# Moving the attention product of a graph aggregation from GpSimd to ScalarE

## The chip, the cores and the metric

The kernel runs on one core of a Trainium2 chip. The metric is the time of one execution on the device in microseconds, the median of several runs. Before the change it is 2922.18 us (three runs, 2920.59 to 2925.79).

## What is computed

The program is a small two-layer tower: token embedding, attention, a graph attention step that gates experts, a second attention, a second set of experts. The change lies in the graph attention step alone. Of the reference, cut to that:

```python
h = (x_flat @ W_gat).reshape(M, HEADS, NUM_EXPERTS)      # 4 heads x 4
a_src = (h * att_src).sum(-1)
a_dst = (h * att_dst).sum(-1)
e = jax.nn.leaky_relu(a_src[src] + a_dst[dst], negative_slope=0.2)
e_max = jax.ops.segment_max(e, dst, num_segments=M)
ee = jnp.exp(e - e_max[dst])
denom = jax.ops.segment_sum(ee, dst, num_segments=M)
alpha = ee / (denom[dst] + 1e-16)
msg = h[src] * alpha[:, :, None]
agg = jax.ops.segment_sum(msg, dst, num_segments=M)
```

There are 262144 edges, sorted by destination before this step; each looks up the 16 numbers of its source's `h`.

## The kernel before, in words

`aggregate` (L1638 on) lays the edges out as 128 partitions x 2048 columns and works through them at two grains.

**Groups** (`g`, 128 of them, 16 columns each). A group is looked up by matmul. SP loads its codes (L1684) onto all partitions. From the codes VectorE makes two of three one-hot tables (`compare`, L1780) and ScalarE the third, in two passes: a square (`apart`, L1744), then a ReLU (`together`, L1750). TensorE multiplies them with the table, 144 matmuls into one of two PSUM tiles (`look_up`, L1695). VectorE picks each edge's row out of PSUM with 12 predicated copies (`take`, L1792) into `got`, whose innermost 16 elements are the features of an edge. `hot` and PSUM are double-buffered: lookup `g` needs both kinds of one-hot of `g`, and `take(g-2)`.

**Blocks** (`b`, 16 of them, 8 groups or 128 columns each, four in a ring in `got`). When a block is full, GpSimd multiplies its rows with the attention weights `att` into `product`, in two halves (L1731). Then VectorE's `edge_step(b, n)` does the rest in eight steps, one to each group that it serves meanwhile: step 0 waits for the product and reduces it to scores (L1805 on), step 1 scans for the running maximum, step 2 makes the exponents, ScalarE takes Exp (L1767), step 3 multiplies the rows in `got` by the weights in place (L1831), and steps 4 to 7 each run five scans along the columns into `rows` (L1842). ScalarE's queue then stores `rows` (L1738).

VectorE's order in iteration `g` is `compare(g+1)`, the edge steps due, `take(g)`. ScalarE's is `apart(g+2)`, `together(g+1)`, then a store or an Exp if one is due. Which step is due is set by one function:

```python
def edges_at(b):

    return max(EDGES_AT + (PER_BLOCK - 1) * b, PER_BLOCK * (b + 1) + 2)
```

So blocks 0 to 10 begin seven groups apart (20, 27, ... 90), and step 7 of one block falls into the same iteration as step 0 of the next; blocks 11 to 15 begin eight apart (98, ... 130). GpSimd's halves are held back by a count of VectorE's compares (`hot_ready`), so that they run in iterations `edges_at(b) - 2` and `edges_at(b) - 1`: beside steps 5 and 6 of the block before for those seven apart, beside steps 6 and 7 for the others. At the head, around group 17, VectorE also spreads `dst_rows` along the columns with long scans (`spread_step`), and TensorE waits for parts of that.

Of the kernel before, what the change touches and what calls it, by code (L numbers as in the profile page):

```python
# [10 lines left out]
ACT = mybir.ActivationFunctionType  # L11
AX = mybir.AxisListType

P = 128
# [7 lines left out]
GF = GH * GE  # L22
# [7 lines left out]
class Stage(ExitStack):  # L30
# [9 lines left out]
    def sb(self, name, shape, dt=F32):  # L40
        return self.enter_context(self.nc.sbuf_tensor(self.tag + name, shape, dt))
# [463 lines left out]
SPLITS, GROUPS, SLOTS = 3, 3, 6  # L505
# [3 lines left out]
COL_GROUPS = COLS // GC  # L509
# [1113 lines left out]
EB = 128  # L1623
EDGE_BLOCKS = COLS // EB
PER_BLOCK = EB // GC
STEPS_B = 34


RING, AHEAD = 4, 3
# [3 lines left out]
def edges_at(b):  # L1633

    return max(EDGES_AT + (PER_BLOCK - 1) * b, PER_BLOCK * (b + 1) + 2)


def aggregate(nc, c, w, code_row, masks, table, not_first, minus_low, has_none, heads, start_i, start_rows, slot_rows, last_rows):  # L1638

    with Stage(nc, c) as ctx:  # L1640
# [7 lines left out]
        att = sb("att", [P, GF])  # L1648
        got = sb("got", [P, RING, EB, GF])
        dst_rows = sb("dst_rows", [P, COLS, GH])  # L1650
        pair, begin = sb("pair", [P, 2, GH]), sb("begin", [P, GH])
        product = sb("product", [P, EB, GF])
# [11 lines left out]
        loaded, hot_ready, looked_up, slots_taken, taken, multiplied, step, ask, told, rows_ready, setup, squared, hot_by_act = (  # L1664
            ctx.sem(s) for s in
            ("loaded", "hot_ready", "looked_up", "slots_taken", "taken", "multiplied", "step", "ask", "told", "rows_ready", "setup", "squared", "hot_by_act"))
# [4 lines left out]
        with nc.Block() as block:  # L1671

            @block.sync
            def _(sp):
                sp.dma_start(att[:, :], on_every_partition(w["att_src"], GF)).then_inc(loaded, 16)
                groups = code_row.rearrange("(g n) -> g n", n=GC * P)
                for g in range(COL_GROUPS):
                    if g >= AHEAD:
                        sp.wait_ge(hot_ready, (GROUPS - 1) * (g - AHEAD + 1))
                        sp.wait_ge(squared, g - AHEAD + 1)  # L1680
                    if g == SCAN_AT + 2:
                        sp.wait_ge(sent, 16 * TILES)
                        sp.dma_start(dst_rows[:, :, :], start_rows.rearrange("(p c) f -> p c f", p=P)).then_inc(rows_in, 16)
                    sp.dma_start(code[:, g % AHEAD], groups[g:g + 1, :].to_broadcast([P, GC * P])).then_inc(code_in[g % AHEAD], 16)  # L1684
# [33 lines left out]
            @block.gpsimd  # L1718
            def _(pool):
                for t in range(TILES):  # L1720
                    nc.gpsimd.indirect_dma_start(start_rows, bass.IndirectOffsetOnAxis(ap=start_i[:, t:t + 1], axis=0),  # L1721
                                                 heads[:, t], None, bounds_check=EDGES - 1, oob_is_err=False).then_inc(sent, 16)
                pool.wait_ge(loaded, 16)
                for b in range(EDGE_BLOCKS):
                    pool.wait_ge(taken, 2 + (b + 1) * PER_BLOCK)
                    if b:
                        pool.wait_ge(step, b * STEPS_B - STEPS_B + 1)
                    for j in range(2):
                        part = slice(j * EB // 2, (j + 1) * EB // 2)
                        pool.wait_ge(hot_ready, (GROUPS - 1) * min(edges_at(b) + j, COL_GROUPS))  # L1730
                        nc.gpsimd.tensor_tensor(product[:, part], got[:, b % RING, part], att[:, :].unsqueeze(1).to_broadcast([P, EB // 2, GF]),  # L1731
                                                ALU.mult).then_inc(multiplied, 1)

            @block.scalar
            def _(act):
                def store(b):
                    act.wait_ge(rows_ready, b + 1)
                    act.dma_start(slot_rows.rearrange("(p c) f -> p c f", p=P)[:, b * EB:(b + 1) * EB], rows[:, b % 2]).then_inc(stored[b % 2], 16)  # L1738

                def apart(g):  # L1740
                    act.wait_ge(code_in[g % AHEAD], 16 * (g // AHEAD + 1))
                    if g >= 2:
                        act.wait_ge(hot_by_act, g - 1)
                    nc.scalar.activation(square[:, g % 2], code[:, g % AHEAD], ACT.Square, bias=minus_name[:, 0:1]).then_inc(squared, 1)  # L1744

                def together(g):
                    act.wait_ge(squared, g + 1)
                    if g >= 2:
                        act.wait_ge(looked_up, g - 1)
                    nc.scalar.activation(hot[:, g % 2, GROUPS - 1], square[:, g % 2], ACT.Relu, scale=-1.0, bias=c.ones[:, 0:1]).then_inc(hot_by_act, 1)  # L1750

                act.wait_ge(setup, GROUPS)
                apart(0)
                apart(1)
                together(0)
                for g in range(edges_at(EDGE_BLOCKS - 1) + PER_BLOCK + 1):
                    if g + 2 < COL_GROUPS:
                        apart(g + 2)
                    if g + 1 < COL_GROUPS:
                        together(g + 1)  # L1760
                    for b in range(EDGE_BLOCKS):
                        if g == edges_at(b) + PER_BLOCK:
                            store(b)
                    for b in range(EDGE_BLOCKS):
                        if g == edges_at(b) + 2:
                            act.wait_ge(ask, b + 1)
                            nc.scalar.activation(weight[:, :, :, :], ex[:, :, :, :], ACT.Exp).then_inc(told, 1)  # L1767
                for half in range(2):
                    act.wait_ge(stored[half], 16 * EDGE_BLOCKS // 2)

            @block.vector
            def _(dve):
# [9 lines left out]
                def take(g):  # L1782
                    b, at = g // PER_BLOCK, g % PER_BLOCK * GC
                    dve.wait_ge(looked_up, g + 1)
                    if b >= RING and at == 0:
                        dve.wait_ge(multiplied, 2 * (b - RING + 1))
                    HC = GC // 2
                    for k in range(SLOTS):
                        for s in range(2):
                            if k:  # L1790
                                dve.wait_ge(slots_taken, g * 2 * (SLOTS - 1) + 2 * k - 1 + s)
                            last = v.copy_predicated(got[:, b % RING, at + s * HC:at + (s + 1) * HC],  # L1792
                                                     masks[:, k, g * GC + s * HC:g * GC + (s + 1) * HC].unsqueeze(2).to_broadcast([P, HC, GF]),
                                                     row_ps[g % 2][:, s * HC:(s + 1) * HC, k * GF:(k + 1) * GF])
                            if k < SLOTS - 1:
                                last.then_inc(slots_taken, 1)
                    dve.wait_ge(slots_taken, (g + 1) * 2 * (SLOTS - 1))
                    last.then_inc(taken, 1)

                def edge_step(b, n, done):  # L1800
                    half, cols = b % 2, slice(b * EB, (b + 1) * EB)
                    g = got[:, b % RING]
                    if n == 0:
                        dve.wait_ge(multiplied, 2 * (b + 1))
                        done.add(v.tensor_reduce(head[:, :, :], product[:, :, :].rearrange("p c (h e) -> p c h e", h=GH), AX.X, ALU.add))  # L1805
                        if b:
                            done.add(v.tensor_copy(peak[:, half, :, 0:1], peak[:, 1 - half, :, EB:EB + 1]))
# [73 lines left out]
                for g in range(edges_at(EDGE_BLOCKS - 1) + PER_BLOCK):  # L1881
                    if g + 1 < COL_GROUPS:
                        compare(g + 1)
                    if SCAN_AT - 1 <= g <= TURN_AT:
                        spread_step(g - SCAN_AT)
                    for b in range(EDGE_BLOCKS):
                        n = g - edges_at(b)
                        if n == 0:
                            done = Done(step, b * STEPS_B)
                        if 0 <= n < PER_BLOCK:  # L1890
                            edge_step(b, n, done)
                    if g < COL_GROUPS:
                        take(g)
# [703 lines left out]
```

## Time and profile before

| what | value |
|---|---|
| median of three runs | 2922.18 us |
| the profiled execution | 2922.97 us, of it 2921.2 us span |
| aggregation in the span | 1205 us (first lookup) to 2147 us (last scan) |
| busy over the whole span | PE 2275.8, DVE 2246.4, ACT 1286.9, POOL 437.6 us |
| `L1695` lookups, PE | 18432 matmuls, 821.8 us |
| `L1842` scans, DVE | 240 of the kind that reads `got`, 149.9 us, mean 735 ns, median 530 ns, longest 2647 ns |
| `L1731` products, POOL | 32, 83.3 us, mean 2605 ns |

Busy shares over the whole span mix stages with different limits. The aggregation is read by itself: by windows of time, by who waits for whom, and by the timeline of one block, in which each engine's instructions stand in order of their start. The timeline merges neighbours of one kind into one row with a count; its second column is then the time that all of them took. Lines such as L1842 are lines of the kernel before; below the change everything stands one line further on, and `apart` and `together` ten lines earlier.

### The profile page before, as it was taken

The page shows a single profiled execution, that of the slowest core. Times are in us where ns is not written, and L with a number is a line of the kernel's source. Part 1 is how long each engine was busy: PE and PEld are TensorE (multiplying, and loading weights), DVE is VectorE, ACT ScalarE, POOL GpSimd, SP SyncE. Part 2 cuts the span into 40 slices and gives each one's busy share as a digit, 9 for nine tenths or more (in the row PEclk, how much of TensorE's full clock was granted, in tenths as well). Part 3 has the DMA queues.
Part 4 walks back from the last instruction along what each step waited for, and adds up shares of the span by engine and source line. Part 5 has one row for each costly group of instructions (what it writes and reads, how often), then busy time and mean ns, then how long its engine had stood idle before and what let it go on. Part 6 is the DMA issues. An engine that isn't in the chain of part 4 may idle for free. (4 is left out here: it accounts for less than half of the span.)

```text
span 2921.2 us, 63066 instructions
## 1 busy us (share of the span) xinstructions
PE 2275.8 (78%) x25655; PEld 1795.6 (61%) x25655; DVE 2246.4 (77%) x4534; ACT 1286.9 (44%) x1812; POOL 437.6 (15%) x464
## 2 busy tenths in 40 slices
PE   2787899277885558796989898999938949996678
PEld 1455578266774334796989898899926624332555
DVE  3899999988877258469999999999953852666478
ACT  0343479266772002554655555565514321334233
POOL 0000000000004600541101001010044400100046
PEclk9999999588996678897999999999958965998589
DMA  2888920000003100331232323223230000000000
GB/s 79 253 279 281 294 73 1 0 1 1 1 1 114 24 0 1 95 132 58 100 115 96 112 97 112 94 103 120 79 111 7 1 1 0 0 0 0 0 9 29
DMA packets 78590, 209.87 MB, mean 72 GB/s; under 512 B 22598, under 2 KB 40390, under 8 KB 74696
## 3 DMA queue, kind: packets, MB, share of 16 engines
q1 hardware_dynamic: 70024, 180.27, 19.2%
q10 hardware_dynamic: 2304, 25.17, 2.1%
q0 software_dynamic: 6144, 3.03, 0.7%
q8 instruction: 54, 0.88, 0.1%
q14 instruction: 64, 0.52, 0.1%
HBM read 170.24 MB, written 38.14 MB: 71 GB/s over the span
## 5 line engine op out<-in xcount | busy, mean ns | idle before, releaser
L1695 PE MATMUL s_row_ps<-s_table,s_hot 128*128 128x96 bf16 x18432 | 821.8, 210 | 89.1 <-DVE s_hot L1780 67.2
L1695 PEld LDWEIGHTS s_row_ps<-s_table,s_hot 128*128 128x128 bf16 x18432 | 817.2, 100 | 93.7 <-issue 71.1
L272 PE MATMUL s_dist_ps<-s_gap,s_pick 128*128 128x256 f32 x2048 | 498.8, 396 | 20.2 <-ACT s_gap L288 20.2
L288 ACT ACTIVATE s_gap<-s_query,s_negkey 128x256 f32<-128x256 f32 x1024 | 429.7, 503 | 143.1 <-PE s_dist_ps L272 132.3
L272 PEld LDWEIGHTS s_dist_ps<-s_gap,s_pick 128*128 128x128 f32 x2048 | 387.9, 195 | 128.3 <-ACT s_gap L288 55.3
L1792 DVE COPY_PREDICATED s_got<-s_masks,s_row_ps 128x128 f32<-128x128 uint8 x1536 | 317.1, 302 | 69.9 <-PE s_row_ps L1695 68.6
L1750 ACT ACTIVATE s_hot<-s_square,ones 128x2048 bf16<-128x2048 bf16 x128 | 255.9, 1999 | 184.1 <-PE s_row_ps L1695 183.9
L1744 ACT ACTIVATE s_square<-s_code,s_minus_name 128x2048 bf16<-128x2048 f16 x128 | 256.0, 2000 | 100.4 <-DMA s_code<-code_row 86.2
L1731 POOL TENSOR_TENSOR s_product<-s_got,s_att 128x1024 f32<-128x1024 f32 x32 | 83.3, 2605 | 760.7 <-DVE s_hot L1780 720.0
L1780 DVE TENSOR_SCALAR s_hot<-s_code,s_code_name 128x2048 bf16<-128x2048 f16 x256 | 181.9, 759 | 5.6 <-DMA s_code<-code_row 5.6
L673 DVE SCALAR_TENSOR_TENSOR s_kept<-s_hi,s_half_p,s_row_ps 128x1024 f16<-128x1024 uint8 x128 | 163.3, 1276 | 0.0
L1842 DVE TENSOR_TENSOR_SCAN s_rows<-s_weight,s_rows,s_got 128x128 f32<-128x128 f32 x240 | 149.9, 735 | 0.0
L700 PE MATMUL s_row_ps<-s_hot,s_table 128*64 128x512 f16 x512 | 81.9, 399 | 62.6 <-DVE s_hot L666 60.9
L961 POOL IOTA s_node_i<- 128x8192 int32 x1 | 7.2, 7163 | 820.4 <-POOLq L1582 820.4
L765 DVE TENSOR_TENSOR s_sorted_keys<-s_cols 128x512 f32<-128x512 f32 x150 | 104.7, 698 | 19.0 <-ACT s_cols L870 18.8
L666 DVE TENSOR_SCALAR s_hot<-s_lo,part_f 128x2048 f16<-128x2048 f16 x128 | 96.2, 752 | 24.6 <-DMA s_lo<-lo_row 23.1
L766 DVE TENSOR_TENSOR s_sorted_keys<-s_cols 128x512 f32<-128x512 f32 x150 | 104.7, 698 | 0.0
L2346 ACT ACTIVATE s_e<-s_s_ps,s_peak 128x1024 f32<-128x1024 f32 (+3 forms) x64 | 53.3, 833 | 110.9 <-DVE s_peak L2418 110.9
L2386 PE MATMUL s_o_ps<-s_e,s_value 128*64 128x512 f32 (+3 forms) x208 | 89.1, 543 | 13.2 <-DVE s_value L2425 10.4
L1721 POOL DMA_INDIRECT start_rows<-s_heads,s_start_i x64 | 66.3, 1037 | 200.0 <-POOLq L1132 180.8
L2375 PE MATMUL s_s_ps<-s_q,s_key 64*128 (+3 forms) x208 | 93.6, 564 | 2.3 <-POOL s_key L2330 2.3
L2016 PEld LDWEIGHTS s_y_ps<-s_w_sb,s_hid 128*128 128x128 f32 x512 | 70.4, 202 | 39.6 <-issue 27.8
(454 smaller groups left out, 3193.5 us busy)
## 6 DMA issues: line engine op xcount, KB each, us to landing
s_lo<-lo_row SPq DMA_DIRECT2D x128, 512.0 KB, 5.6
s_code<-code_row SPq DMA_DIRECT2D x128, 512.0 KB
slot_rows<-s_rows ACTq DMA_DIRECT2D x16, 1536.0 KB, 5.3
s_hi<-hi_row SPq DMA_DIRECT2D x256, 64.0 KB, 4.0
s_words_i<-in_tokens SPq DMA_DIRECT2D x1, 4096.0 KB, 11.8
start_rows<-s_got SPq DMA_DIRECT2D x4, 1024.0 KB, 7.7
s_dst_rows<-start_rows SPq DMA_DIRECT2D x1, 4096.0 KB, 12.5
s_x_t<-x_rows SPq DMA_DIRECT2D x1, 4096.0 KB, 13.8
```

What stands on the lines that cost most here:

```text
L272: nc.tensor.matmul(self.dist_ps[row % 2][:, :], self.pick[:, HALF - 1 - u:3 * HALF - 1 - u], self.gap[:, n % self.AHEAD], start=False, sto ...
L288: self.nc.scalar.activation(self.gap[:, n % self.AHEAD], self.query[:, row // 4], ACT.Relu, bias=self.negkey[:, n:n + 1]).then_inc(self.ga ...
L666: v.tensor_scalar(hot[:, g % 2], lo[:, g % 4], c.part_f[:, 0:1], None, ALU.is_equal).then_inc(hot_ready, 1)
L673: v.scalar_tensor_tensor(kept[:, g % 2], hi[:, g % 4], half_p[:, 0:1], row_ps[g % 2][:, :], ALU.is_equal, ALU.mult).then_inc(kept_ready, 1)
L765: done.add(v.tensor_tensor(new[0], low, high, low_op))
L766: done.add(v.tensor_tensor(new[1], low, high, high_op))
L1695: last = nc.tensor.matmul(row_ps[half][:, k, 0:SLOTS * GF], hot[:, half, m, k * P:(k + 1) * P], table[:, s, m].rearrange("p k f -> p (k f) ...
L1744: nc.scalar.activation(square[:, g % 2], code[:, g % AHEAD], ACT.Square, bias=minus_name[:, 0:1]).then_inc(squared, 1)
L1750: nc.scalar.activation(hot[:, g % 2, GROUPS - 1], square[:, g % 2], ACT.Relu, scale=-1.0, bias=c.ones[:, 0:1]).then_inc(hot_by_act, 1)
L1780: v.tensor_scalar(hot[:, g % 2, m], code[:, g % AHEAD], code_name[:, m:m + 1], None, ALU.is_equal).then_inc(hot_ready, 1)
L1792: last = v.copy_predicated(got[:, b % RING, at + s * HC:at + (s + 1) * HC], masks[:, k, g * GC + s * HC:g * GC + (s + 1) * HC].unsqueeze(2 ...
L1842: done.add(v.tensor_tensor_scan(rows[:, half, :, f], weight[:, 1, k], new, rows[:, 1 - half, EB - 1, f:f + 1] if b else 0.0, ALU.mult, ALU ...
```

## The change

GpSimd's loop over the blocks goes. ScalarE gets `weigh(b, first)`, called in its own iterations `edges_at(b) - 2` and `edges_at(b) - 1`, behind `together`: eight activations in each, one for each of 16 features, each a copy of 128 columns of one feature with `att` of that feature as the scale. The counts of `multiplied` that VectorE waits for become 16 a block in place of 2. The in-place messages that the change's name also speaks of (L1831) are there in both kernels.

```diff
             @block.gpsimd
...
-                pool.wait_ge(loaded, 16)
-                for b in range(EDGE_BLOCKS):
-                    pool.wait_ge(taken, 2 + (b + 1) * PER_BLOCK)
-                    if b:
-                        pool.wait_ge(step, b * STEPS_B - STEPS_B + 1)
-                    for j in range(2):
-                        part = slice(j * EB // 2, (j + 1) * EB // 2)
-                        pool.wait_ge(hot_ready, (GROUPS - 1) * min(edges_at(b) + j, COL_GROUPS))
-                        nc.gpsimd.tensor_tensor(product[:, part], got[:, b % RING, part], att[:, :].unsqueeze(1).to_broadcast([P, EB // 2, GF]),
-                                                ALU.mult).then_inc(multiplied, 1)
...
             @block.scalar
...
+                def weigh(b, first):
+                    act.wait_ge(taken, 2 + (b + 1) * PER_BLOCK)
+                    if b:
+                        act.wait_ge(step, b * STEPS_B - STEPS_B + 1)
+                    for f in range(first, first + GF // 2):
+                        nc.scalar.activation(product[:, :, f], got[:, b % RING, :, f], ACT.Copy, scale=att[:, f:f + 1]).then_inc(multiplied, 1)
+
+                act.wait_ge(loaded, 16)
                 for g in range(edges_at(EDGE_BLOCKS - 1) + PER_BLOCK + 1):
                     if g + 2 < COL_GROUPS:
                         apart(g + 2)
                     if g + 1 < COL_GROUPS:
                         together(g + 1)
+                    for b in range(EDGE_BLOCKS):
+                        if g in (edges_at(b) - 2, edges_at(b) - 1):
+                            weigh(b, (g - edges_at(b) + 2) * GF // 2)
...
-                        dve.wait_ge(multiplied, 2 * (b - RING + 1))
+                        dve.wait_ge(multiplied, GF * (b - RING + 1))
...
-                        dve.wait_ge(multiplied, 2 * (b + 1))
+                        dve.wait_ge(multiplied, GF * (b + 1))
```

ScalarE's queue in the aggregation, an Exp and the three pairs behind it, before the change (the semaphores waited for stand in brackets; `looked_up` is TensorE's, `code_in` SP's loads, `hot_by_act` and `squared` its own):

```order
L1767 ACTIVATE s_weight<-s_ex 128x1024 [waits s18_ask]
L1744 ACTIVATE s_square<-s_code,s_minus_name 128x2048 [waits s18_hot_by_act,s18_code_in2]
L1750 ACTIVATE s_hot<-s_square,ones 128x2048 [waits s18_looked_up,s18_squared]
L1744 ACTIVATE s_square<-s_code,s_minus_name 128x2048 [waits s18_hot_by_act,s18_code_in0]
L1750 ACTIVATE s_hot<-s_square,ones 128x2048 [waits s18_looked_up,s18_squared]
L1744 ACTIVATE s_square<-s_code,s_minus_name 128x2048 [waits s18_hot_by_act,s18_code_in1]
L1750 ACTIVATE s_hot<-s_square,ones 128x2048 [waits s18_looked_up,s18_squared]
```

The same place of ScalarE's queue with the change, from the third of these pairs on:

```order
L1734 ACTIVATE s_square<-s_code,s_minus_name 128x2048 [waits s18_hot_by_act,s18_code_in1]
L1740 ACTIVATE s_hot<-s_square,ones 128x2048 [waits s18_looked_up,s18_squared]
L1751 ACTIVATE s_product<-s_got,s_att 128x128 [waits s18_step,s18_taken]
L1751 ACTIVATE s_product<-s_got,s_att 128x128 x7
L1734 ACTIVATE s_square<-s_code,s_minus_name 128x2048 [waits s18_hot_by_act,s18_code_in2]
L1740 ACTIVATE s_hot<-s_square,ones 128x2048 [waits s18_looked_up,s18_squared]
L1751 ACTIVATE s_product<-s_got,s_att 128x128 [waits s18_step,s18_taken]
L1751 ACTIVATE s_product<-s_got,s_att 128x128 x7
L1734 ACTIVATE s_square<-s_code,s_minus_name 128x2048 [waits s18_hot_by_act,s18_code_in0]
L1740 ACTIVATE s_hot<-s_square,ones 128x2048 [waits s18_looked_up,s18_squared]
```

Two bursts of eight activations stand between pairs of square and ReLU where there was nothing; the pairs themselves keep their order.

GpSimd's queue before, from its 64 indirect stores of `heads` on, with the first three of the 32 products:

```order
L1721 DMA start_rows<-s_heads,s_start_i 262144x4 x64
L1731 TENSOR_TENSOR s_product<-s_got,s_att 128x1024 [waits s18_hot_ready,s18_taken,s18_loaded]
L1731 TENSOR_TENSOR s_product<-s_got,s_att 128x1024 [waits s18_hot_ready]
L1731 TENSOR_TENSOR s_product<-s_got,s_att 128x1024 [waits s18_hot_ready,s18_step,s18_taken]
```

And with the change:

```order
L1721 DMA start_rows<-s_heads,s_start_i 262144x4 x64
L1671 UNCONDITIONAL_BRANCH
L1959 UNCONDITIONAL_BRANCH [waits barrier_Pool_Activation_PE_DVE_SP_gather]
L1962 DMA s_mine<-slot_rows,s_end_i 128x24 x64
L1971 TENSOR_TENSOR s_y<-s_y,s_gates 128x1024 [waits s19_y_read,s19_gates_ready]
```

All 32 products are gone from it; GpSimd goes from its stores to the barrier at the end of the aggregation.

## Rows read from the trace of the kernel before

**Rows 1.** Windows over the aggregation: busy us (x count) of PE, PEld, DVE, ACT, POOL, then PEclk, DMA share, GB/s.

```profile
1205.00:2147.00 942.00, 822.67 (x18435) 817.48 (x18435) 869.82 (x2347) 520.73 (x271) 141.28 (x88) 0.94 0.28 99
```

**Rows 2.** Waits, 1205 to 2180 us: who waited for whom, us in total, times, longest.

```profile
ACT s_hot L1750 <- PE s_row_ps L1695: 183.9, 101, 21.2
...
DVE s_got L1792 <- PE s_row_ps L1695: 68.6, 28, 11.0
PE s_row_ps L1695 <- DVE s_hot L1780: 67.2, 29, 5.0
```

**Rows 3.** Timeline, steps of block 4, products of block 5: start us, us, engine, line, operation, out<-in, count.

```profile
1560.06 1.41 DVE L1780 TENSOR_SCALAR s_hot<-s_code,s_code_name 128x2048 bf16<-128x2048 f16 x2
...
1570.10 1.42 DVE L1780 TENSOR_SCALAR s_hot<-s_code,s_code_name 128x2048 bf16<-128x2048 f16 x2
...
1591.62 2.06 DVE L1842 TENSOR_TENSOR_SCAN s_rows<-s_weight,s_rows,s_got 128x128 f32<-128x128 f32 x5
...
1593.52 2.48 DVE L1792 COPY_PREDICATED s_got<-s_masks,s_row_ps 128x128 f32<-128x128 uint8 x12
...
1597.19 4.14 DVE L1842 TENSOR_TENSOR_SCAN s_rows<-s_weight,s_rows,s_got 128x128 f32<-128x128 f32 x5
1597.47 2.40 POOL L1731 TENSOR_TENSOR s_product<-s_got,s_att 128x1024 f32<-128x1024 f32 x1 [41.09 <-DVE s_hot L1780]
...
1611.23 1.41 DVE L1780 TENSOR_SCALAR s_hot<-s_code,s_code_name 128x2048 bf16<-128x2048 f16 x2
```

**Rows 4.** Timeline of PE alone: one lookup is 144 matmuls; in brackets the wait before it.

```profile
1561.71 6.28 PE L1695 MATMUL s_row_ps<-s_table,s_hot 128*128 128x96 bf16 x144 [1.39 <-DVE s_hot L1780]
1571.76 39.73 PE L1695 MATMUL s_row_ps<-s_table,s_hot 128*128 128x96 bf16 x864 [3.77 <-DVE s_hot L1780]
...
2091.61 24.64 PE L1695 MATMUL s_row_ps<-s_table,s_hot 128*128 128x96 bf16 x576 [1.56 <-DVE s_hot L1780]
```

**Rows 5.** Windows after a long wait of PE, and where its waits are short (columns of Rows 1).

```profile
1571.80:1578.00 6.20, 6.20 (x83) 6.20 (x84) 6.17 (x21) 0.00 (x0) 0.00 (x0) 0.53 0.27 97
...
2083.00:2116.00 33.00, 30.67 (x718) 30.58 (x719) 32.26 (x93) 12.03 (x7) 0.00 (x0) 1.00 0.13 45
```

**Rows 6.** ScalarE's prices, from the page: out<-in xcount | busy us, mean ns | idle before.

```profile
L288 ACT ACTIVATE s_gap<-s_query,s_negkey 128x256 f32<-128x256 f32 x1024 | 429.7, 503 | 143.1 <-PE s_dist_ps L272 132.3
...
L1744 ACT ACTIVATE s_square<-s_code,s_minus_name 128x2048 bf16<-128x2048 f16 x128 | 256.0, 2000 | 100.4 <-DMA s_code<-code_row 86.2
```

**Rows 7.** ScalarE by form: copies whose elements lie apart on one side.

```profile
L1239 ACT COPY s_stage<-s_out_t 64x512 f32 x16 | 16.0, 1069 | 0.6 <-ACTq L1235 0.6
L2264 ACT COPY s_x<-s_x_t 64x1024 f32 x8 | 15.3, 1936 | 55.4 <-DVE s_v L2295 54.9 <-PEq L2269 0.5
```

**Rows 8.** Timeline of the head of the aggregation, scans of `dst_rows` and of the carry.

```profile
1316.75 8.75 DVE L1862 TENSOR_TENSOR_SCAN s_dst_rows<-s_not_first,s_dst_rows 128x2048 f32<-128x2048 bf16 x2
...
1329.08 10.86 DVE L1862 TENSOR_TENSOR_SCAN s_dst_rows<-s_not_first,s_dst_rows 128x2048 f32<-128x2048 bf16 x2
...
1344.28 2.32 DVE L1872 TENSOR_TENSOR_SCAN s_rows<-s_rows 4x128 f32<-4x128 f32 x1
...
1346.65 0.26 PE L1711 MATMUL s_row_ps<-ident,s_rows 4*128 4x4 f32 x1 [5.80 <-DVE s_rows L1872]
```

**Rows 9.** Timeline of POOL alone: first halves of blocks 1, 10, 11 and 14.

```profile
1398.50 3.62 POOL L1731 TENSOR_TENSOR s_product<-s_got,s_att 128x1024 f32<-128x1024 f32 x1 [52.18 <-DVE s_hot L1780]
...
1853.41 2.40 POOL L1731 TENSOR_TENSOR s_product<-s_got,s_att 128x1024 f32<-128x1024 f32 x1 [41.12 <-DVE s_hot L1780]
...
1910.26 2.42 POOL L1731 TENSOR_TENSOR s_product<-s_got,s_att 128x1024 f32<-128x1024 f32 x1 [46.78 <-DVE s_hot L1780]
...
2068.06 2.40 POOL L1731 TENSOR_TENSOR s_product<-s_got,s_att 128x1024 f32<-128x1024 f32 x1 [42.52 <-DVE s_hot L1780]
```

**Rows 10.** Timeline of the end: the last scans of block 14, then the reduce of block 15.

```profile
2118.67 6.54 DVE L1842 TENSOR_TENSOR_SCAN s_rows<-s_weight,s_rows,s_got 128x128 f32<-128x128 f32 x6
...
2126.86 2.29 DVE L1805 TENSOR_REDUCE s_head<-s_product 128x512 f32<-128x2048 f32 x1
```

## The prediction

> **What bounds the kernel now.** The windows come first. Over the 942 us of the aggregation VectorE is busy for 870 us, TensorE for 823, ScalarE for 521, GpSimd for 141 [rows 1]; VectorE is the engine without room. The waits say the same: TensorE waits 29 times for VectorE's one-hot, 67.2 us in all, and VectorE 28 times for TensorE's lookup, 68.6 us [rows 2]. The two hold each other, and neither waits for GpSimd's product. So taking GpSimd's 83 us away is worth nothing by itself; what counts is what its work does to the other two.
>
> The timeline shows that. Five scans of steps 4 to 7 take 2.06 us when GpSimd is idle, and 4.14 us each time a product half starts beside them [rows 3]. The product starts 0.28 us behind the scans and one of the five then takes over 2.5 us in place of 0.5. Each half therefore costs VectorE 4.14 - 2.06 = **2.08 us**, and it follows the product: the head, where the long scans of `dst_rows` stand beside it, shows a pair at 10.86 us against 8.75 for the like pair before it [rows 8], and at the end six scans take 6.54 us beside two halves [rows 10], where 6/5 of 2.06 is 2.5. Data or code order do not explain these; an engine that keeps the other out does. ScalarE at work beside the same scans shows nothing of the kind: its square and ReLU fill over half of the stage, and five scans are still 2.06 us.
>
> **What TensorE can do.** A lookup alone is 6.28 us, four in a row 24.64 [rows 4], so one follows another after (24.64 - 6.28)/3 = **6.12 us**. A stretch of seven groups now takes VectorE from 1560.06 to 1611.23, 51.17 us [rows 3]; TensorE would need 7 x 6.12 = 42.84. It loses 1.39 and 3.77 us to waits in it, and the six lookups behind the long wait take 39.73 us where 5 x 6.12 + 6.28 = 36.88 is due [rows 4]: 2.85 us go because the granted clock is 0.53 there, the 1.2 GHz level for most of a lookup. Where its waits are 1.6 us, the clock stays at 1.00 [rows 5].
>
> **The change, part by part.**
>
> *Stretches of seven groups.* VectorE's work in one is 51.17 us less the average wait 68.6/28 = 2.45 [rows 2], 48.7; less two halves, 44.6 us. That is above TensorE's 42.84, and the work is uneven: the iteration that holds step 7 of one block and step 0 of the next takes 1570.10 - 1560.06 = 10.04 us [rows 3], 3.92 over a lookup. TensorE absorbs of that what the double buffer gives: the take after lookup `g` (2.48 us as recorded, 0.1 of it under the next instruction) and the compare behind it (1.41, and 0.24 to the first matmul) [rows 3, 4] are due within one lookup, so 6.12 - 0.16 - 4.05 = 1.9 us of lateness are free. It waits 3.92 - 1.9 = 2.0 us a stretch, too short to drop the clock. New stretch: 42.84 + 2.0 = **44.84 us**. From block 1 to block 10, nine stretches, the trace has 1853.41 - 1398.50 = 454.91 us [rows 9]; 9 x 44.84 = 403.56: **-51.4 us**.
>
> *Block 10 to 11.* Eight groups, with one double iteration: 1910.26 - 1853.41 = 56.85 [rows 9] becomes 44.84 + 6.12 = 50.96: **-5.9 us**.
>
> *Stretches of eight.* Step 0 stands alone here: 10.04 less the five scans of step 7, 2.06, is 7.98, 1.86 over a lookup and just within the 1.9. So TensorE runs through: 8 x 6.12 = 48.96 us. Block 11 to 14 took 2068.06 - 1910.26 = 157.80; three times 48.96 is 146.88: **-10.9 us**.
>
> *Head.* The pair of scans gives back 10.86 - 8.75 = 2.11, and the 4-partition scan, 2.32 beside the second half where one of its length is 0.41 (2.06/5), 1.9 [rows 3, 8]. TensorE waits for both (5.80 us for the second): **-4.0 us**.
>
> *End.* One more stretch of eight gives 3.6. Then block 15's reduce waits for its product: now it starts at 2126.86, 8.2 us after block 14's scans resume at 2118.67 [rows 10]. With ScalarE it waits for 16 activations, 6.8 us by the price below, and 0.1: 1.3 less. **-4.9 us**.
>
> *What ScalarE takes on.* 256 activations of 128 elements that lie 64 bytes apart in what they read and in what they write. The trace has no such row. From below: elements side by side cost (2000 - 503)/(2048 - 256) = 0.835 ns each and 289 ns fixed with one pointer operand, and neighbours overlap by 503 - 429.7/1.024 = 83 ns [rows 6]: 313 ns. From the nearest rows: copies whose elements are 256 bytes apart on one side take (1936 - 1069)/512 = 1.69 ns each [rows 7]: 289 + 217 - 83 = **0.423 us**, which I take, since ScalarE's reading and writing are stages of one pipe. From above: both sides pay, 0.835 + 2 x 0.86 = 2.55 ns: 0.532 us. So a burst is 3.4 us (2.5 to 4.3) and all of them 108 us (80 to 136), against 942 - 521 = 421 us of room [rows 1]. (The Trainium skill, "ScalarE: Activation LUTs", section "What ACT_TABLE_LOAD costs", gives one element a cycle for every function, 0.833 ns, with no word on spacing. By it the burst would be near the lower end, and the end of the stage 1.8 us earlier; rows 7 show twice that for spaced elements, and the measurement decides.)
>
> Behind a burst in ScalarE's queue stand the next square and ReLU; TensorE waits for the ReLU, VectorE for the Exp, SP's code load for the square. The ReLU for lookup `g+1` may start when lookup `g-1` ends and takes 2.0 of the 6.12 us until it is due: 4.1 us of lateness are free. Two burst iterations take 2 x (2 x 2.0 + 3.4) = 14.8 us against two lookups, 12.24: 2.5 late, and 2.1 are made up in each iteration without a burst. At the upper price 4.3 late, 0.2 over. The burst waits for `taken` only from block 10 on, where the last take ends about as the ReLU does. The other edits (counts of 16, GpSimd's shorter queue) move nothing: GpSimd has no work behind the products before the barrier.
>
> **Sum.** -4.0 - 51.4 - 5.9 - 10.9 - 4.9 = -77 us on the profiled execution's 2922.97, which is 0.8 above the median: **2846 us**. With the price between its bounds the sum moves by -2 to +6.
>
> **Rivals.**
> - *ScalarE's bursts make TensorE wait somewhat.* Lateness after two bursts is 16 x price - 4.24; over 0.52 us it exceeds 4.1. At 0.65 us TensorE waits 2.1 us a block, in part on top of its 2.0, and the end is 3.6 later: -65 to -47, 2858 to 2876. For it: nothing in the trace is spaced on both sides. Against: 0.65 needs 3.5 ns an element, twice rows 7.
> - *ScalarE becomes the bound, and the kernel slower.* Place: the ReLU in the iterations of a burst. At 1.0 us the lateness is 11.8, TensorE waits 7.7 a block, and the clock falls as after 3.77 us, 2.9 more: stretches of 53.4 and 59.5 us for 51.17 and 52.6. 9 x 2.2 + 2.7 (block 10 to 11) + 4 x 6.9 - 4 (head) + 7.9 (end) = +54: 2977. It decides from about 0.8 us, where stretches of 50.2 and 56.4 come to no change. It takes over 4.6 ns an element; rows 7 speak against. (The Trainium skill, "SBUF — State Buffer", section "Door 1: The DMA port swizzle", says that every access that crosses to a new 16-byte line pays a penalty; here each element does, on both sides. It names no amount; rows 7, spaced too, give 0.86 ns.)
> - *The long scans are not GpSimd's doing* but belong to steps 5 and 6: no change, 2922. Against: in stretches of eight, and at the end, they move with the product.
> - *VectorE's uneven iteration costs TensorE nothing*: 9 x 2.0 more, 2828. Against: 10.04 us of it is VectorE's own work.
>
> **Chances.** Forecast 0.72, with its own range 2838 to 2855; bursts in the way 0.13; slower 0.06; nothing 0.03; the last 0.06. The range 2832 to 2872 holds the forecast and most of the second. A measurement can tell 0.2% (6 us) here: faster 0.91, same 0.03, slower 0.06.
>
> **What would show it.** Right: the longest scan of L1842's successor falls from 2647 ns to some 550; stretches of seven near 45 us and of eight near 49; TensorE's waits for VectorE's one-hot once a stretch, near 2 us, and the clock at 1.00 between; the activations near 0.51 us each as recorded. Wrong: TensorE waiting for ScalarE's ReLU, activations over 0.6 us, or scans that stay at 4.14 us.

## The result, and the profile after

| what | before | after |
|---|---|---|
| median of four runs | 2921.66 us | 2842.39 us (2838.93 to 2859.69) |
| ratio after to before | | 0.9738, 95% interval 0.9697 to 0.9779 |
| profiled execution | 2922.97 us | 2838.93 us |
| first lookup to last scan | 1205.14 to 2146.99: 941.85 us | 1200.51 to 2065.44: 864.93 us |

The change takes 79 us off the median. Of the 84.0 us between the two profiled executions 76.9 lie in the aggregation; the other 7 lie before and behind it, in work that the change doesn't touch. Executions of the changed kernel spread by some 20 us. In the three that were profiled, 15 of them come from a later stage, the scores of the second attention, which takes about 182.6 us in two and 197.7 us in the third; the aggregation is therefore also compared by itself below.

The window over the aggregation, of the changed kernel (columns of rows 1), and the waits in it:

```profile
1205.00:2066.00 861.00, 790.44 (x18367) 788.02 (x18363) 807.02 (x2348) 614.68 (x524) 54.66 (x52) 0.97 0.30 108
```

```profile
ACT s_hot L1740 <- PE s_row_ps L1695: 98.6, 53, 15.2
...
DVE s_got L1793 <- PE s_row_ps L1695: 51.0, 27, 10.6
...
PE s_row_ps L1695 <- DVE s_hot L1781: 23.5, 12, 4.8
```

Against [rows 1] VectorE is 63 us less busy, ScalarE 94 more, GpSimd 87 less, and the granted clock rises from 0.94 to 0.97. TensorE waits for VectorE's one-hot 12 times in place of 29, 23.5 us in place of 67.2 [rows 2]. No row has TensorE waiting for ScalarE's ReLU within the blocks. The groups of the page:

```profile
L1751 ACT ACTIVATE s_product<-s_got,s_att 128x128 f32<-128x128 f32 x256 | 108.9, 521 | 16.8 <-DVE s_got L1793 16.8
...
L1843 DVE TENSOR_TENSOR_SCAN s_rows<-s_weight,s_rows,s_got 128x128 f32<-128x128 f32 x240 | 98.7, 511 | 0.0
```

The same 240 scans took 149.9 us, 735 ns on average, before. The timeline of one block of the changed kernel answers to [rows 3, 4]:

```profile
1546.45 43.00 PE L1695 MATMUL s_row_ps<-s_table,s_hot 128*128 128x96 bf16 x1008 [1.85 <-DVE s_hot L1781]
...
1564.04 2.03 DVE L1843 TENSOR_TENSOR_SCAN s_rows<-s_weight,s_rows,s_got 128x128 f32<-128x128 f32 x5
...
1566.97 3.40 ACT L1751 ACTIVATE s_product<-s_got,s_att 128x128 f32<-128x128 f32 x8
...
1569.62 2.04 DVE L1843 TENSOR_TENSOR_SCAN s_rows<-s_weight,s_rows,s_got 128x128 f32<-128x128 f32 x5
...
1574.06 3.41 ACT L1751 ACTIVATE s_product<-s_got,s_att 128x128 f32<-128x128 f32 x8
...
1591.31 43.00 PE L1695 MATMUL s_row_ps<-s_table,s_hot 128*128 128x96 bf16 x1008 [1.86 <-DVE s_hot L1781]
```

Every five scans take 2.03 us or so, and the longest single scan that reads `got` falls from 2647 to 535 ns. Seven lookups run in one piece, 43.00 us, with a wait of 1.85 us ahead: a stretch is 1591.31 - 1546.45 = 44.86 us. From 1815.67 on, in the stretches of eight, 36 lookups follow each other in 220.48 us, 6.12 each, without a wait. At the head and at the end [rows 8, 10]:

```profile
1324.08 8.73 DVE L1863 TENSOR_TENSOR_SCAN s_dst_rows<-s_not_first,s_dst_rows 128x2048 f32<-128x2048 bf16 x2
...
1337.16 0.41 DVE L1873 TENSOR_TENSOR_SCAN s_rows<-s_rows 4x128 f32<-4x128 f32 x1
...
2038.57 2.41 DVE L1843 TENSOR_TENSOR_SCAN s_rows<-s_weight,s_rows,s_got 128x128 f32<-128x128 f32 x6
...
2045.32 2.29 DVE L1806 TENSOR_REDUCE s_head<-s_product 128x512 f32<-128x2048 f32 x1 [2.83 <-ACT s_product L1751]
```

### The profile page after: what moved, and what is told of

Same layout as the page of the kernel before. It is cut to its first block and busy times, and to the rows that moved or that the text cites. A ratio compares the mean times of both kernels' runs of the same rounds, so it can differ in the third digit from the quotient of the medians.

```text
span 2837.2 us, 63304 instructions
## 1 busy us (share of the span) xinstructions
PE 2243.4 (79%) x25655; PEld 1766.7 (62%) x25655; DVE 2183.1 (77%) x4534; ACT 1384.4 (49%) x2068; POOL 354.3 (12%) x432
## 5 line engine op out<-in xcount | busy, mean ns | idle before, releaser
L1695 PE MATMUL s_row_ps<-s_table,s_hot 128*128 128x96 bf16 x18432 | 794.1, 207 | 45.6 <-DVE s_hot L1781 23.5
L1695 PEld LDWEIGHTS s_row_ps<-s_table,s_hot 128*128 128x128 bf16 x18432 | 792.3, 98 | 47.4 <-issue 28.6
L1962 POOL DMA_INDIRECT s_mine<-slot_rows,s_end_i x64 | 65.1, 1017 | 815.6 <-POOLq L1671 796.4
L1751 ACT ACTIVATE s_product<-s_got,s_att 128x128 f32<-128x128 f32 x256 | 108.9, 521 | 16.8 <-DVE s_got L1793 16.8
L1843 DVE TENSOR_TENSOR_SCAN s_rows<-s_weight,s_rows,s_got 128x128 f32<-128x128 f32 x240 | 98.7, 511 | 0.0
L765 DVE TENSOR_TENSOR s_cols<-s_sorted_keys 128x512 f32<-128x512 f32 x136 | 92.8, 682 | 0.5
```

The source lines that it names most:

```text
L765: done.add(v.tensor_tensor(new[0], low, high, low_op))
L1695: last = nc.tensor.matmul(row_ps[half][:, k, 0:SLOTS * GF], hot[:, half, m, k * P:(k + 1) * P], table[:, s, m].rearrange("p k f -> p (k f) ...
L1751: nc.scalar.activation(product[:, :, f], got[:, b % RING, :, f], ACT.Copy, scale=att[:, f:f + 1]).then_inc(multiplied, 1)
L1843: done.add(v.tensor_tensor_scan(rows[:, half, :, f], weight[:, 1, k], new, rows[:, 1 - half, EB - 1, f:f + 1] if b else 0.0, ALU.mult, ALU ...
```

## The experiments

The theory: GpSimd's reading held VectorE's scans off, the gain is the end of that, and ScalarE takes the product for nothing because it has room. Rivals: any work of GpSimd at those moments does it, or something that comes once in a block; and ScalarE's room was near its edge. A further question is what holds a stretch of seven at 44.86 us now: the one uneven iteration that serves two blocks (the double iteration below), as the prediction had it, or VectorE's sum, that is all its work in the stretch.

### GpSimd reads, GpSimd only writes

The changed kernel, with GpSimd given idle work at the moments of its old halves: in one kernel a multiplication whose two inputs it reads, in the other five fills that read nothing.

```diff
+                    for j in range(2):
+                        pool.wait_ge(hot_ready, (GROUPS - 1) * min(edges_at(b) + j, COL_GROUPS))
...
+                        nc.gpsimd.tensor_tensor(idle[:, :], ones, ones, ALU.mult).then_inc(idle_done, 1)
```

> The product stays on ScalarE. GpSimd multiplies a constant by itself, 1024 elements at the old moments, into a tile that nobody reads (so nothing waits for it). Theory (a GpSimd instruction that reads SBUF holds off a VectorE scan with two SBUF inputs): the five scans beside it are back at 4.1 us, stretches of seven groups at about 51 us, the time at about 2920 us. Rival (the gain came from where and when the product itself is made, its reads of got or its hand-over): scans stay at 2.04 us, stretches at 44.9, the time at 2842 us.

```diff
+                        for k in range(5):
...
+                            nc.gpsimd.memset(idle[:, :], 1.0).then_inc(idle_done, 1)
```

> As the run with idle reads, but GpSimd only writes: five memsets of 512 elements, about 2.4 us together, at the old moments. Theory (it is GpSimd's reading that holds off the scan): scans 2.04 us, about 2842 us. Rival (any GpSimd work beside a scan does it): scans near 4 us, about 2920 us.

Measured: 2906.71 us with reading (ratio to before 0.9943, 0.9926 to 0.9959), 2847.32 us with writing (0.9734, 0.9718 to 0.9750). Timelines, of the reading kernel and then of the writing one:

```profile
1611.36 33.83 PE L1696 MATMUL s_row_ps<-s_table,s_hot 128*128 128x96 bf16 x758 [3.74 <-DVE s_hot L1791]
...
1635.54 3.67 DVE L1853 TENSOR_TENSOR_SCAN s_rows<-s_weight,s_rows,s_got 128x128 f32<-128x128 f32 x5
1635.76 1.99 POOL L1732 TENSOR_TENSOR s_idle<-ones 128x1024 bf16<-128x1024 f32 x1 [39.76 <-DVE s_hot L1791]
```

```profile
1615.19 2.04 DVE L1853 TENSOR_TENSOR_SCAN s_rows<-s_weight,s_rows,s_got 128x128 f32<-128x128 f32 x5
1615.37 2.86 POOL L1732 MEMSET s_idle<- 128x512 f32 x5 [36.48 <-DVE s_hot L1791]
```

Beside 2.0 us of reading, five scans take 3.65 to 3.67 us, 1.62 more than alone, where the product took 2.08 more. That is 0.78 of the price. The loss, 2906.71 - 2842.39 = 64 us, is 0.78 of the 82 us from the change to the kernel before that ran beside this one (2924.63); the change itself did not run beside it. Within the aggregation alone it is 922.9 - 864.9 = 58.0 of 76.9 us, 0.75: the kernel pays about in proportion. (The expectation put it nearer to before; the idle multiplication turned out shorter than the product, 2.0 us for 2.4.) Beside 2.86 us of writing, the scans stay at 2.04. So the product need not be real, nor touch the same data; a GpSimd that reads is enough, one that only writes is not. The two kernels also differ in the instruction, a multiplication or a fill; no run takes the reading away and keeps the instruction. (The Trainium skill, "SBUF — State Buffer", section "Who interferes with whom", says this: a VectorE instruction with two inputs in SBUF contends with a GpSimd instruction that reads SBUF, not with one that only writes it. These runs agree, at 1.62 and 2.08 us a half.)

### The product kept on GpSimd, moved beside another instruction

The kernel before, with each half gated so that it begins inside a take:

```diff
-                        pool.wait_ge(hot_ready, (GROUPS - 1) * min(edges_at(b) + j, COL_GROUPS))
+                        pool.wait_ge(slots_taken, 2 * (SLOTS - 1) * min(edges_at(b) - 2 + j, COL_GROUPS - 1) + 1)
```

> The kernel before, with the product on GpSimd, but each half begins when the first of the 12 predicated copies of a take is done in place of behind a compare. Theory (only instructions with two SBUF inputs are held off; a copy reads its mask from SBUF and its rows from PSUM): the takes stay at 2.5 us, scans fall to 2.04 us, stretches of seven to about 45 us, the time to 2840 to 2850 us with ScalarE untouched. Rival (GpSimd holds off whatever VectorE does): takes beside a product grow by some 2 us and the time stays near 2920 us.

Measured: 2853.09 us (0.9756, 0.9740 to 0.9772). Its timeline:

```profile
1622.10 2.45 DVE L1792 COPY_PREDICATED s_got<-s_masks,s_row_ps 128x128 f32<-128x128 uint8 x12
1622.55 2.37 POOL L1731 TENSOR_TENSOR s_product<-s_got,s_att 128x1024 f32<-128x1024 f32 x1 [37.04 <-DVE s_got L1792]
...
1624.45 1.69 DVE L1780 TENSOR_SCALAR s_hot<-s_code,s_code_name 128x2048 bf16<-128x2048 f16 x2
1626.06 2.03 DVE L1842 TENSOR_TENSOR_SCAN s_rows<-s_weight,s_rows,s_got 128x128 f32<-128x128 f32 x5
...
1630.31 1.58 DVE L1780 TENSOR_SCALAR s_hot<-s_code,s_code_name 128x2048 bf16<-128x2048 f16 x2
...
1642.17 44.60 PE L1695 MATMUL s_row_ps<-s_table,s_hot 128*128 128x96 bf16 x1008 [2.17 <-ACT s_hot L1750]
```

The take reads PSUM and one mask, and it stays at 2.45 us beside the product; the scans are free. Nearly the whole gain comes without any work on ScalarE. Of the 11 us that it lies behind the change 9.6 are in the aggregation (874.5 us in place of 864.9). Stretches are 45.17 us: the compare behind each of these takes starts before the product has ended, and the two compares take 1.69 and 1.58 us in place of 1.41, 0.45 more. So it isn't only the instructions with two inputs in SBUF that grow beside GpSimd's product, as the expectation had it: a compare reads one tile. Four of nine stretches are 46.6, because seven lookups take 44.60 there in place of 43.00.

### Half a dose

ScalarE makes features 0 to 7, GpSimd features 8 to 15 in one instruction:

```diff
+                    nc.gpsimd.tensor_tensor(product[:, :, GF // 2:GF], got[:, b % RING, :, GF // 2:GF],
+                                            att[:, GF // 2:GF].unsqueeze(1).to_broadcast([P, EB, GF // 2]), ALU.mult).then_inc(multiplied, 1)
```

> Half a dose: ScalarE makes features 0 to 7 of each block's product in one burst, and GpSimd features 8 to 15 in one instruction of 128 x 1024 at the moment of the old second half. If what costs VectorE time is the stretch in which GpSimd reads, one instruction of half the size gives one long step of five scans in a block in place of two: five scans of about 4.1 us once a block, stretches of seven near 45.0 + 2.1 = 47.1 us, and about half of the gain: 2880 us (2870 to 2890). If the long scans were tied to the presence of both halves, or to anything that comes once in a block, the time is either the changed kernel's (2842) or that before (2922).

Measured: 2887.67 us (0.9881, 0.9866 to 0.9896). One step of five scans in a block takes 4.12 us. On the same chip the change takes 2840.16 us and the kernel before 2922.34: the loss is 47.5 us of 82.2, a little over half, and the timeline shows why:

```profile
1559.12 44.60 PE L1695 MATMUL s_row_ps<-s_table,s_hot 128*128 128x96 bf16 x1008 [3.39 <-DVE s_hot L1789]
...
1567.04 2.48 DVE L1801 COPY_PREDICATED s_got<-s_masks,s_row_ps 128x128 f32<-128x128 uint8 x12 [1.29 <-PE s_row_ps L1695]
...
1589.11 4.12 DVE L1851 TENSOR_TENSOR_SCAN s_rows<-s_weight,s_rows,s_got 128x128 f32<-128x128 f32 x5
```

A stretch is 48.0 us: 44.86, 2.1, and most of the 1.29 in which VectorE waits for a lookup. That lookup follows TensorE's wait of 3.39 us, and in the windows the granted clock is 0.72 in its first 6 us, between the 1.2 and 2.4 GHz levels. A long scan is paid twice: once on VectorE, and again when the paused TensorE comes back at a lower clock and VectorE has to wait for it.

### ScalarE's room

All 16 features in each burst, 6.7 us in place of 3.4:

```diff
-                    for f in range(first, first + GF // 2):
+                    for f in range(GF):
```

> As the changed kernel, but each burst makes all 16 features, so all of them twice: 6.8 us a burst. By the prediction's sum ScalarE is 16 x 0.85 - 4.2 = 9.4 us late after two bursts, of which 4.1 are free: TensorE waits 5.3 us a block for ScalarE's one-hot, the granted clock falls behind it (2.9 us more), stretches of seven come to 51 us and of eight to 57 us, the end is 6.8 us later: about 2943 us (2920 to 2955). Rival (ScalarE's idle 310 us take it up): 2850 us, and no wait of TensorE for ScalarE.

Measured: 2929.35 us, 1.0015 of before (0.9999 to 1.0032). Its timeline:

```profile
1589.24 6.73 ACT L1753 ACTIVATE s_product<-s_got,s_att 128x128 f32<-128x128 f32 x16
...
1599.81 6.29 PE L1695 MATMUL s_row_ps<-s_table,s_hot 128*128 128x96 bf16 x144 [0.34 <-ACT s_hot L1740]
...
1610.15 30.04 PE L1695 MATMUL s_row_ps<-s_table,s_hot 128*128 128x96 bf16 x645 [4.05 <-ACT s_hot L1740]
```

The ReLU behind the second burst is late and TensorE waits 4.05 us for it; 29 such waits make 82.6 us, 18.4 of it at the first lookup, as in the change. The sum had 5.3 us of such waiting a block; here it is 0.34 + 4.05. VectorE's reduce also waits for the last products, 15 times and 35.9 us in all, which neither theory had. The gain is gone. This is the prediction's second rival, brought about: at 0.84 us a feature it stands at no change, where that rival put its break-even at about 0.8.

### What spacing costs an activation

The changed kernel with the addresses of the product varied by block: both sides spaced, what is read, what is written, neither.

> The changed kernel, with the addresses of the ScalarE product varied by block (b % 4): in the first block of four both sides stay 64 bytes apart, in the second only what is read is spaced, in the third only what is written, in the fourth both sides lie element by element. Three quarters of the blocks so multiply and store other elements than the reference asks for; the amount of work is the same. Theory that an activation pays once for spacing, whichever side has it (reading and writing as stages of one pipe): about 520 ns recorded for each of the first three forms and about 396 for the last (289 fixed + 128 x 0.835). Rival, each side pays for itself and the sum is hidden elsewhere: the two one-sided forms between, near 455 each. Rival, one side alone pays: one of the two one-sided forms at 396, the other at 520. The time of the whole is to stay within 0.3% of the changed kernel's, 2834 to 2851 us, since ScalarE has room for the dearest of these forms.

Measured: 2838.75 us in one run. ScalarE by form, in that order:

```profile
L1755 ACT ACTIVATE s_product<-s_got,s_att 128x128 f32<-128x128 f32 x64 | 27.1, 513 | 0.7 <-DVE s_got L1803 0.7
L1757 ACT ACTIVATE s_product<-s_got,s_att 128x128 f32<-128x128 f32 x64 | 27.0, 510 | 0.7 <-DVE s_got L1803 0.7
L1759 ACT ACTIVATE s_product<-s_got,s_att 128x128 f32<-128x128 f32 x64 | 20.4, 492 | 2.0 <-DVE s_got L1803 2.0
L1761 ACT ACTIVATE s_product<-s_got,s_att 128x128 f32<-128x128 f32 x64 | 19.4, 387 | 13.1 <-DVE s_got L1803 13.1
```

Spacing on either side adds 105 to 123 ns to 128 elements, and the second side adds 3 to 21 ns: nearly the whole price is paid once. The time of the whole, one execution, lies inside the change's range: ScalarE has room for the dearest form.

### What holds the stretch of seven

The changed kernel, with the double iteration made lighter in three ways: the scans alone redistributed; that, and the copy of the running sums moved to ScalarE ahead of the Exp; that, with the copy two iterations later.

```diff
-                        for f in range((n - 4) * 5, (n - 3) * 5):
+                        for f in range((n - 4) * 6, min((n - 3) * 6, ROW)):
```

> The changed kernel with the 20 scans split 6, 6, 6, 2 over steps 4 to 7 in place of 5, 5, 5, 5, and nothing else: VectorE's work stays the same and only moves from the double iteration to the others. If the stretches of seven are held by the uneven iteration, as the prediction has it, the iteration is 1.2 us lighter, TensorE waits 0.7 us in place of 1.86, and a stretch falls from 44.86 to about 43.7 us: some 11 us off the whole, 2830. If they are held by VectorE's sum over the block (44.5 us busy in 44.86), a stretch stays at 44.86: TensorE's wait is only spread over more places, and the time is the changed kernel's, 2840 to 2844.

```diff
-                        done.add(v.tensor_copy(rows[:, half, :, ROW:OUT].rearrange("p c h -> p h c"), peak[:, half, :, 1:EB + 1]))
...
                         if g == edges_at(b) + 2:
                             act.wait_ge(ask, b + 1)
...
+                            nc.scalar.copy(rows[:, b % 2, :, ROW:OUT].rearrange("p c h -> p h c"), peak[:, b % 2, :, 1:EB + 1])
```

> The changed kernel with the iteration that holds step 7 of one block and step 0 of the next made lighter: the copy of the running sums into the rows goes from VectorE to ScalarE ahead of the Exp, and the 20 scans are split 6, 6, 6, 2 over steps 4 to 7 in place of 5, 5, 5, 5. If the 2 us that TensorE still waits in each stretch of seven come from that one iteration, as the prediction has it, the wait shrinks to about 1.2 us or less, stretches of seven go from 45.0 to about 44.0 us, and the time falls by about 8 us to some 2834 (2828 to 2840). If the stretches are instead held by VectorE's sum over the whole block, only the copy that left counts, under 0.6 us a stretch: 2837 to 2842. If ScalarE has no room beside its bursts for one more copy a block, TensorE begins to wait for the ReLU: over 2842.

```diff
+                        if g == edges_at(b) + 4:
...
+                            nc.scalar.copy(rows[:, b % 2, :, ROW:OUT].rearrange("p c h -> p h c"), peak[:, b % 2, :, 1:EB + 1]).then_inc(copied, 1)
```

> The kernel with the lighter iteration, with ScalarE's copy of the running sums moved from ahead of the Exp to two iterations behind it, where ScalarE has no burst. If VectorE's sum holds the stretches of seven, they are 44.37 us as in the lighter iteration (VectorE lost one copy, 0.5 us net), and the waits for ScalarE's ReLU, 0.47 and 0.30 us a block there, are gone, so that stretches of eight return to 48.96 us: from the first lookup to the last scan about 860 us in place of 864.9, some 5 us less than the changed kernel on the same chip, about 2836. If the uneven iteration holds them, with the ReLU's waits gone: stretches of 43.7, 2830. If the copy now makes a lookup wait in its new place: no gain.

One stretch in the windows of four kernels: the change, the scans redistributed, the copy ahead of the Exp, the copy in the gap.

```profile
1546.45:1591.31 44.86, 43.00 (x1008) 42.88 (x1009) 44.47 (x133) 34.95 (x32) 0.00 (x0) 1.00 0.30 117
```

```profile
1545.09:1589.80 44.71, 43.00 (x1008) 42.88 (x1009) 44.32 (x133) 34.97 (x32) 0.00 (x0) 1.00 0.32 118
```

```profile
1549.06:1593.43 44.37, 43.18 (x1009) 42.91 (x1010) 43.97 (x132) 36.21 (x33) 0.00 (x0) 1.00 0.32 119
```

```profile
1544.70:1588.79 44.09, 43.00 (x1009) 42.89 (x1010) 43.70 (x132) 36.01 (x33) 0.00 (x0) 1.00 0.32 119
```

In all four VectorE (third column) is busy for all but 0.39 or 0.40 us. With the scans redistributed the double iteration is 1.1 us lighter, yet the stretch loses only 0.15 us; the 43.7 us that the uneven iteration would give do not come. What holds then is VectorE's sum, 44.71 us. Whether it also holds the change is told by the takes, first in the change, then with the scans redistributed:

```profile
1571.53 2.45 DVE L1793 COPY_PREDICATED s_got<-s_masks,s_row_ps 128x128 f32<-128x128 uint8 x12
...
1575.21 2.04 DVE L1843 TENSOR_TENSOR_SCAN s_rows<-s_weight,s_rows,s_got 128x128 f32<-128x128 f32 x5
1577.24 2.48 DVE L1793 COPY_PREDICATED s_got<-s_masks,s_row_ps 128x128 f32<-128x128 uint8 x12
```

```profile
1576.89 2.46 DVE L1793 COPY_PREDICATED s_got<-s_masks,s_row_ps 128x128 f32<-128x128 uint8 x12
```

In the change a take begins 1.91 us behind the start of the scans ahead of it (1569.62 to 1571.53), but the take ahead of the double iteration begins 2.03 us behind them. The lookup that it needs is the fifth from 1546.45 on and ends at 1546.45 + 6.28 + 4 x 6.12 = 1577.21 [rows 4]; the take starts at 1577.24. So once a stretch VectorE waits for TensorE by about 0.1 us, as TensorE waits for VectorE behind the double iteration, and this ring through both engines holds the change at 44.86. With the scans redistributed the same take starts 1.04 us behind the end of its lookup (1545.09 + 30.76 = 1575.85), the ring is open, and VectorE's sum, 0.15 us lower, is what is left. With the copy gone from VectorE too, the sum is 44.09 us. The copy ahead of the Exp didn't reach that, because it brought a new wait:

```profile
1561.93 30.77 PE L1695 MATMUL s_row_ps<-s_table,s_hot 128*128 128x96 bf16 x720 [0.47 <-ACT s_hot L1740]
...
1580.50 2.48 DVE L1796 COPY_PREDICATED s_got<-s_masks,s_row_ps 128x128 f32<-128x128 uint8 x12
...
1927.06 49.13 PE L1695 MATMUL s_row_ps<-s_table,s_hot 128*128 128x96 bf16 x1152 [0.30 <-ACT s_hot L1740]
```

TensorE waits for the ReLU, and VectorE for TensorE: the take at 1580.50 needs the third lookup from 1561.93 on, which ends at 1561.93 + 6.28 + 2 x 6.12 = 1580.45. In stretches of eight, where TensorE is the bound, the wait makes 49.44 us of 48.96, the head (to lookup 27) grows by 3.8 us, and from the first lookup to the last scan nothing is won: 864.9 us, as in the change on the same chip (2844.47 us for the whole beside 2840.16; the intervals overlap). With the copy in the gap the wait is gone, and from the first lookup to the last scan the profile has 854.9 us beside 865.2 for the change on the same chip. The medians don't show these 10 us:

> The changed kernel once more, unedited, so that the kernel with the lighter iteration stands beside it on the same chip: 2842 us (2838 to 2848).

> The changed kernel, unedited, on the same chip as the two above: 2841 us (2838 to 2846).

> The kernel with the copy in ScalarE's gap once more, unedited, since single executions of one kernel lie up to 20 us apart in the stages outside the aggregation. If its 10 us within the aggregation (854.9 us from the first lookup to the last scan in its first profile, 865.2 in that of the changed kernel on the same chip) come through to the whole, the median is near 2832 us where before is near 2922 (ratio 0.969 to 0.972); if the stages behind give them back, 2840 or more.

| kernel | median, range, ratio to before (95%) |
|---|---|
| change, beside the copy ahead of the Exp | 2840.16 (2837.52 to 2852.40), 0.9726 (0.9706 to 0.9746) |
| copy ahead of the Exp | 2844.47 (2840.41 to 2861.20), 0.9743 (0.9717 to 0.9768) |
| change, beside the two below | 2851.07 (2848.51 to 2860.41), 0.9749 (0.9736 to 0.9762) |
| scans alone | 2853.70 (2843.51 to 2856.25), 0.9750 (0.9729 to 0.9771) |
| copy in the gap | 2849.86 (2834.89 to 2852.58), 0.9737 (0.9713 to 0.9760) |
| copy in the gap, once more | 2842.53 (2833.89 to 2853.05), 0.9711 (0.9683 to 0.9740) |

The intervals overlap, and the change beside the two below came out above its expected 2838 to 2846. The copy in the gap is shorter within the aggregation in both of its profiles (854.9 and 855.0 us), and its shortest execution is 2833.89 us against 2837.52. Both profiles have the longer second attention, 197.7 us; so has one profile of the change, on the chip of the first, and there 2849.86 us stand against 2860.41, 10.6 apart, about as much as the aggregations are (10.3). That it beats the change over the whole is still not shown by the medians, because the 15 us in the second attention come and go.

## Why the prediction was right, and where it was not

The forecast of 2846 us lies 3.6 above the median, and its sum within the aggregation, -77.1 us, met -76.9. By its steps, cut in both traces where lookups 27, 90, 98 and 122 (counted from 0) start:

| step | predicted | measured |
|---|---|---|
| head | -4.0 | -5.5 |
| nine stretches of seven | -51.4 | -49.6 |
| block 10 to 11 | -5.9 | -6.2 |
| stretches of eight | -10.9 | -10.6 |
| end | -4.9 | -5.0 |

- *GpSimd's product costs VectorE 2.08 us a half*: shown, by the idle reads, the half dose, and the product moved off the scans.
- *TensorE loses a second share to waits and to the clock behind them*: the half dose shows it by itself.
- *A wait of 2.0 us is "too short to drop the clock"*: this rested on waits of 1.6 us, and it is the term that was mis-sized. In the change eight of nine stretches, from wait to wait, are 44.85 to 44.92 us, but behind a wait of 1.92 us seven lookups take 44.60 us in place of 43.00. That stretch is 46.45 us and makes most of the 1.8 us that the step fell short.
- *The head* gave 1.5 us more than its two scans. Most of it is the clock again: behind a wait of 4.96 us before and 4.83 us after, one lookup took 9.0 us before (granted clock 0.68 in that time, between the 1.2 and 2.4 GHz levels) and 7.5 us after (0.85 in the same length of time). The sum had no term for it.
- *An activation of 0.423 us*: bursts of 3.40 us are 0.425 each. The choice, one spaced side, is what the four forms show, and the upper bound, where both sides pay, is out; why the price is paid once, the prediction's stages of one pipe, is not shown. (The Trainium skill, "SBUF — State Buffer", section "Door 1: The DMA port swizzle", has a penalty for each access that crosses to a new 16-byte line. The forms agree that there is one, 0.8 to 1.0 ns an element, but it doesn't add up over the two sides.)
- *ScalarE has 4.1 us of lateness free*: in the change no lookup of a block waits for the ReLU, with doubled bursts each block does.
- *The wait for block 15's product*: 16 activations, 6.7 us, as worked out; VectorE waits 2.83 us for them.
- *"It waits 3.92 - 1.9 = 2.0 us a stretch"*: right in size, 1.85 us, and in mechanism, since the take ahead of the double iteration waits for its lookup. That this limit is the one that holds was partly luck. VectorE's sum, which the prediction had worked out at 44.6 us and set aside because 44.84 was larger, is 44.71 us measured: the two lie 0.15 us apart, less than some of the terms were off.
- *The last rival, 2828 us*, is what was worked out wrongly. Without the uneven iteration VectorE's sum would still hold the stretch, so 9 x 0.15 = 1.4 us was to be had, not 9 x 2.0. The scans redistributed show it: 44.71 us where the uneven iteration alone would give 43.7.

## What to carry to other kernels

Before work is moved off an engine for being slow, look at what runs beside it: here GpSimd's instruction was on nobody's path, and its whole cost fell on VectorE's two-input scans and, through them, on TensorE's clock; starting it beside the takes brought back nearly as much as moving it. When two engines feed each other, write down both sums of a stretch and every ring of waits through the two, and take the largest. Where two lie within a few tenths of a microsecond, look whether either engine still waits for the other; an edit that lifts one limit then tells how much there is to gain before the next one holds, here 0.15 us of a wait of 1.85.

## What was not expected

- A short wait of TensorE doesn't always cost clock. After 1.85 us the granted clock stays at 1.00. After 1.92 us in one stretch of the change it is 0.72 over the next 6 us, and the next seven lookups take 44.60 us in place of 43.00; so they do after 2.17 and 2.19 us with the moved product, while after 2.05 us and once after 2.18 they don't. The row of the change:

```profile
1455.14 44.60 PE L1695 MATMUL s_row_ps<-s_table,s_hot 128*128 128x96 bf16 x1008 [1.92 <-DVE s_hot L1781]
```

- The second attention's scores take 182.6 or 197.7 us in the same kernel (and about 190.6 us in some of the edited ones). The rows are of the change, in two executions:

```profile
L2376 PE MATMUL s_s_ps<-s_q,s_key x208: 269/589/1219, 2395.0 to 2577.6; 64*128 x91, 64*128 64x512 f32 x8, 64*128 64x256 f32 x2, 64*128 64x384 f32 x2
```

```profile
L2376 PE MATMUL s_s_ps<-s_q,s_key x208: 269/589/1219, 2402.0 to 2599.7; 64*128 x91, 64*128 64x512 f32 x8, 64*128 64x256 f32 x2, 64*128 64x384 f32 x2
```

What decides between them was not looked into.
